# Layer norm handed from stage to stage, no work for absent batches, and sums turned in the product bank: a five-stage transformer kernel on one core

## The edit

Four things are changed.

1. The output tile of the layer norm is one tile shared by all stages (`k.xh`). In its last group each stage also computes stats, mean and norm (D's copy, in C) of the first group of the next stage, and that stage starts at the transposes: `first_is_ready` and `first_rstd_is_ready` raise the semaphores that the removed instructions would have raised. At the heads of B, C and E `act_full` stands behind the first weight's rounding, and in B `dve_rest` stands ahead of the rest of Wq.
2. Nothing is computed for the absent batch: in A, B and D its values, turns, projections and evacuations are skipped, semaphores are raised instead, and the fills and padding rows are gone.
3. In D all four transposes of the sums go to bank PJ, right behind the first scores of the batch, with one evacuation on ACT at `m = 0`; the keys' product waits for it. DVE's half is gone. POOL waits for the widened sums (`rce_done`) before it splits the context, adds to the tokens at `m = 2`, and splits the normalised group in two steps, two tiles at a time.
4. In C and E all four norms stand at j = 2, the transposes behind part 3, `act_full` at j = 4; the rounding stays at j = 5.

```diff
 class LN:
+    def first_is_ready(self, dve):
+        for s in (self.stats_done, self.mean_done, self.norm_done):
+            dve.sem_inc(s, GB)
+    def first_rstd_is_ready(self, pool):
+        pool.sem_inc(self.var_done, 1)
+        pool.sem_inc(self.rstd_done, 1)
...
 # A, POOL
-            nc.gpsimd.memset(k.x[:, 1 + B:1 + B + GB, :], 0.0).then_inc(k.pad_set, 1)
-            nc.gpsimd.memset(k.x[:, 0, :], 0.0).then_inc(k.pad_set, 1)
-            nc.gpsimd.memset(P[:, 1, :, :, :].rearrange("p j u n -> p (j u n)"), 0.0).then_inc(init, 1)
-            nc.gpsimd.memset(PT[:, :, :, :].rearrange("p j u n -> p (j u n)"), 0.0).then_inc(init, 1)
-            nc.gpsimd.memset(v[:, GB - 1, :], 0.0).then_inc(init, 1)
 # A, DVE
-            nc.vector.memset(sm[:, 1, :, :].rearrange("p j u -> p (j u)"), 1.0).then_inc(init, 1)
-            dve.wait_ge(init, 4)
-            dve.wait_ge(k.pad_set, 2)
...
-                    if s in (1, 2) and g < NG - 1:
+                    if s == 1 and g == NG - 1:
+                        dve.wait_ge(x_done, X0 + 1 + GB)
+                    if s in (1, 2):
                         ln.dve_stats(nc, dve, g + 1, 2 * s - 2)
 # A, PE
             def tail(i, t, n):
+                if i == 0:
+                    return
...
 # B, ACT
-                if i == 1:
+                if i == 0:
                     ln.act_full(nc, act, 0, (TB[:, 0, :], TB[:, 1, :]))
                     ln.act_round(nc, act, 0)
 # B, PE
-                        values(i - 1, (m - 1) % 4)
+                        if i:
+                            values(i - 1, (m - 1) % 4)
...
-                            project(0)
+                            if t:
+                                project(0)
 # C and E, ACT (head)
+                if i == 0:
+                    ln.act_full(nc, act, 0, TB)
                 if i == (1 if gated else 0):
-                    ln.act_full(nc, act, 0, TB)
                     ln.act_round(nc, act, 0)
 # C and E, DVE
+                    if g == NG - 1 and gated and j == 2:
+                        dve.wait_ge(x_done, 2)
+                        for b in range(GB):
+                            ln.dve_norm(nc, dve, NG, b, norm=False)
-                    if j in (2, 3):
-                        for b in range(2 * j - 4, 2 * j - 2):
+                    if j == 2:
+                        for b in range(GB):
                             ln.dve_norm(nc, dve, g + 1, b)
 # C and E, PE
-                    if j == HT // 2 and g < NG - 1:
+                    if j == HT // 2 - 1 and g < NG - 1:
                         ln.pe_turn(nc, pe, k, g + 1, TB)
 # D, POOL
                         if m == 0 and t < B - 1:
+                            pool.wait_ge(rce_done, t + 1)
                             context_split(t + 1, 1 - b % 2)
...
-                        if m == 3:
-                            x_update(t)
+                        if m == 2 and t > 1:
+                            x_update(t - 1)
 # D, ACT
             def rsums(t):
-                act.wait_ge(rb_mm, 2 * t + 2)
-                nc.scalar.activation(rbs[:, 2 * N:4 * N].rearrange("p (j n) -> p j n", j=2), TB[:, :, SPARE:SPARE + N],
-                                     ACT.Copy).then_inc(rb_act, 1)
+                act.wait_ge(rb_mm, t + 1)
+                act.wait_ge(o_out, t)
+                nc.scalar.activation(rbs[:, :], PJ[:, 0:MT * N], ACT.Copy).then_inc(rb_act, 1)
 # D, DVE
-            dve.wait_ge(v_out, 1)
-            nc.vector.memset(OB[:, 0:MT * N], 0.0).then_inc(init, 1)
...
+                        if g == NG - 1 and b == 0:
+                            if m == 0:
+                                dve.wait_ge(y_out, Y0 + 1 + GB)
+                            ln.dve_stats(nc, dve, 0, m, k.y)
+                            if m == 3:
+                                ln.dve_mean(nc, dve, 0, True)
+                        if g == NG - 1 and b == 1:
+                            ln.dve_norm(nc, dve, NG, m, src=k.y, norm=True, rstd=1)
 # D, PE
-            def rsums(half):
+            def rsums(t):
+                pe.wait_ge(rce_done, t + 1)
+                pe.wait_ge(y_out, t + Y0)
...
                         scores(t, m)
+                        if m == 0 and t:
+                            rsums(t)
...
                 if m == 0:
                     pe.wait_ge(y_out, t + Y0)
+                    pe.wait_ge(rb_act, t + 1)
```

More of the change, by code:

```diff
@@ L110, with __init__ @@
 class LN:
-    def __init__(self, nc, sb, sem, p, src, gain, shift, norm=True):
+    def __init__(self, nc, sb, sem, p, xh, src, gain, shift, norm=True):
         self.src, self.gain, self.shift, self.norm = src, gain, shift, norm
@@ L805, in group @@
                             queries_split(t + 1, (b + 1) % GB, m)
-                        if m == 2:
+                        if m == 2 and t:
                             x_update(t - 1)
-                        if not last and b == 0 and m == 3:
+                        if b == 0 and m == 3:
                             ln.pool_rstd(nc, pool, k, g + 1)
@@ L1303, in _ @@
         def _(dve):
[L1304 to L1306 removed]
+            ln.first_is_ready(dve)
             for i, c in enumerate(parts):
```

248 lines of the change are left out of this document (122 added, 126 removed).

## The computation

```
# block 0 (16 heads of 64; _ln has a gain and a shift)
x = attn(ln(x, g1, b1), ln(x, g1, b1), Wq1, Wk1, Wv1, Wo1, bo1) + x     # stage A
x = attn(ln(x, g2, b2), context, Wq2, Wk2, Wv2, Wo2, bo2) + x           # stage B
h = ln(x, g3, b3) @ Wp + bp;  a, gate = split(h)
x = (a * gelu(gate)) @ Wf + bf + x                                      # stage C
# block 1 (16 heads of 16)
q = x @ Wq + bq;  k = xf @ Wk + bk;  v = xf @ Wv + bv
out = softmax(q*SCALE @ k.T) @ v @ Wo + bo                              # stage D
h = gelu(ln(out, ln_g, ln_b) @ W1 + b1)
out = out + h @ W2 + b2;  return x + out                                # stage E
# attn: softmax over keys of (q @ k.T * scale), times v, then @ Wo + bo
```

## Where the time went without the edit

| what | value |
|---|---|
| median of three runs | 1556.76 us (1553.67 to 1557.21) |
| the profiled execution: its own time, its span | 1555.33 us, 1553.6 us |
| PE busy | 1425.3 us (92% of the span) |
| DVE busy | 965.5 us (62%) |
| ACT busy | 873.3 us (56%) |
| POOL busy | 371.8 us (24%) |

### Profiler output for the unedited kernel

The page is one execution under the profiler, slowest core; times in us unless marked ns, Lnnn a source line. Parts: engine busy times, 40 slices in busy tenths (PEclk is TensorE's granted clock), DMA queues, the critical chain, the costliest instruction groups (busy, mean ns, idle before and its releaser), DMA issues. The chain is left out here.

```text
span 1553.6 us, 30742 instructions
## 1 busy us (share of the span) xinstructions
PE 1425.3 (92%) x12194; PEld 1206.3 (78%) x12194; DVE 965.5 (62%) x1768; ACT 873.3 (56%) x2431; POOL 371.8 (24%) x537
## 2 busy tenths in 40 slices
PE   5999999989999999999999969996989899897697
PEld 4787878768888888888888858995777677775586
DVE  5556474658767776777677754545666756665442
ACT  3455473755555665665566544332767667576454
POOL 2010110042211221112111000004565646462100
PEclk9999999989999999999999969997999999999799
DMA  9000000002000000000000002001000000000000
GB/s 246 9 1 1 1 1 1 1 28 97 9 9 8 14 11 9 9 9 8 9 8 9 1 1 83 1 1 28 14 16 17 17 9 17 16 9 1 1 24 24
DMA packets 25070, 30.30 MB, mean 20 GB/s; under 512 B 1408, under 2 KB 22880, under 8 KB 24672
## 3 DMA queue, kind: packets, MB, share of 16 engines
q1 hardware_dynamic: 24928, 28.33, 6.4%
HBM read 26.49 MB, written 1.84 MB: 18 GB/s over the span
## 5 line engine op out<-in xcount | busy, mean ns | idle before, releaser
L832 ACT ACTIVATE B_probs<-banks,B_neg_max 112x375 f32<-112x375 f32 x256 | 143.5, 574 | 111.3 <-DVE B_neg_max L932 111.3
L1627 ACT ACTIVATE D_probs<-banks,D_neg_max 112x375 f32<-112x375 f32 x256 | 143.5, 573 | 62.7 <-DVE D_neg_max L1722 62.7
L1722 DVE TENSOR_REDUCE D_neg_max<-banks 112x2 f32<-112x750 f32 x128 | 114.1, 933 | 92.9 <-PE banks L1849 92.9
L780 POOL TENSOR_TENSOR B_q_hi<-B_q_group,ones 128x224 fp32r<-128x224 f32 x64 | 36.8, 575 | 407.9 <-PE banks L1041 360.5
L932 DVE TENSOR_REDUCE B_neg_max<-banks 112x2 f32<-112x750 f32 x128 | 114.2, 934 | 28.0 <-PE banks L1041 26.9
L633 PE MATMUL banks<-B_ctxT,B_wk_hi 128*128 128x378 f32 x384 | 115.7, 355 | 1.6 <-issue 1.5
L633 PE MATMUL banks<-B_wv_hi,B_ctxT 128*126 128x512 f32 x288 | 105.9, 421 | 0.0
L1856 PE MATMUL banks<-ident,D_probs 112*126 112x112 f32 x780 | 101.4, 267 | 4.2 <-DVE D_probsT L1727 4.1
L940 DVE TENSOR_SCALAR B_probs<-B_probs,B_rsums 112x375 f32<-112x375 f32 x256 | 102.0, 441 | 4.5
L949 DVE TENSOR_TENSOR B_k_lo<-banks,B_k_hi 128x378 fp32r<-128x378 f32 x128 | 69.9, 548 | 53.0 <-ACT B_k_hi L846 53.0
L1064 PE MATMUL banks<-ident,B_probs 112*126 112x112 f32 x768 | 95.8, 260 | 5.6 <-DVE B_probs L940 4.2
(11 more groups left out here) (332 smaller groups left out, 3931.7 us busy)
## 6 DMA issues: line engine op xcount, KB each, us to landing
ctx<-in_ctx_dram SPq DMA_DIRECT2D x32, 189.0 KB
ctx<-in_ctx_dram SPq DMA_DIRECT2D x32, 92.2 KB
w_stage<-in_L_xattn_Wq_dram SPq DMA_DIRECT2D x2, 1024.0 KB, 7.7
w_stage<-in_L_xattn_Wp_dram SPq DMA_DIRECT2D x1, 2048.0 KB, 8.2
w_stage<-in_L_xattn_W_dram SPq DMA_DIRECT2D x2, 1024.0 KB, 6.3
out_dram<-x_tokens SPq DMA_DIRECT2D x4, 448.0 KB, 3.2
x_tokens<-in_x_dram SPq DMA_DIRECT2D x1, 1344.0 KB, 19.3
w_stage<-in_L_xattn_Wk_dram SPq DMA_DIRECT2D x1, 1024.0 KB, 9.7
```

The source lines that it names most:

```text
L832: nc.scalar.activation(P[:, c, 0:S], SB[0:N, c, 0:S], ACT.Exp, bias=nm[:, c:c + 1], accum_out=sm[:, c:c + 1]).then_inc(exp_done, 1)
L1627: nc.scalar.activation(P[:, m % 2, j, 0:S], SB[0:N, j, 0:S], ACT.Exp, bias=nm[:, m % 2, j:j + 1], accum_out=sm[:, odd, 4 * m + j:4 * m + j ...
L1722: nc.vector.tensor_reduce(nm[:, m % 2, 2 * half:2 * half + 2], SB[0:N, 2 * half:2 * half + 2, 0:S], AX.X, ALU.max, negate=True).then_inc(m ...
```

## On the chip

Faster: a run takes 3.4% less time than it did.

| | before | changed |
|---|---|---|
| median | 1555.8 us (4 runs, 1553.67 to 1557.21) | 1502.24 us (4 runs, 1501.21 to 1503.09) |
| ratio, 95% interval | | 0.9657 (0.964 to 0.9673) |
| the profiled execution: its time, its span | 1555.33 us, 1553.6 us | 1503.09 us, 1501.3 us |

The change is faster by 3.4%, and the time lies 4 us above the forecast of 1498 and inside its range. Where the 52.2 us between the two profiled executions come from can be read by cutting PE's timeline at the same places in both: the first product of k in A, the end of A's last values, first scores and last values of B, first and last product of C, first and last scores of D, first and last product of E (the last product of C and of E is counted until 0.16 behind its start, in both kernels).

What follows compares the result with a forecast made beforehand. PE, busy 92% of the span, was taken to bound the kernel, so only its waits could pay. Terms A -10.3, B -0.3, C -4.4, D -35.1, E -7.3 summed to -57.4: 1498 us, range 1486 to 1512.

Steps and rivals of the forecast that it cites:

- A, head: Start of A: without POOL's fills holding the four norms, the first product of k starts earlier; -4.9 us.
- A, absent batch: A: PE work on the absent batch's values and projections goes; -5.4 us.
- B: B: about 4 us of PE work leaves the first batch, but a context load wait takes it; -0.3 us.
- C and E, heads: Starts of C and E: turns start earlier, C giving back 1.7 to weights work; C -2.9 us, E -4.6.
- C and E, spreading: Inside C and E: waits of L1390 for `hidden_lo` vanish or shrink; -1.5 us in C, -2.7 in E.
- D, head: Start of D: held copies L158 and POOL's fills go (5.0), and PE's wait for bank OB's fill (1.5); -6.5 us.
- D, first batch: D's first batch: first step falls from 6.05 to 4.2 to 4.4, and a projection worth 0.95 goes; -2.8 us.
- D, first steps: First steps of D's batches: eight from 5.23 to 4.4, three from 11.39 to about 5.7; -24.7 us in all.
- the batch's slack of 1.5: D: PE busy 17.84 of 19.30 us in a batch, so standing 0.6 or so at L1863 would be hidden.
- The hold: D, `b = 3` batches: POOL's work delays DVE's widening L1748, up to 4.77 us; its loss and following steps' gain, -18.6 us.
- The rule: VectorE and GpSimd share an exclusive port lock per instruction, issue order deciding; would expose E's new norms in D, giving 1513.
- rival 3: D, t = 13: E's four new norms are held, 4.25 each in place of 0.41; +15.4 us, 1513; chance 0.03.

Runs made afterwards that it cites:

- e5: Changed kernel with POOL's fills kept at the heads of A and D: first product of k at 20.35 us, D's head 24.58 us.
- e11: Changed kernel with B's second context loaded at the stage's start and A's absent-batch semaphores raised at the start of ACT's program: median 1499.44 us, ratio 0.9637.
- e3: Changed kernel with B's second context load issued at the stage's start: median 1500.69 us, ratio 0.9656.
- e4: Kernel before the change with B's second context load issued at the stage's start: B's third step from 9.00 to 8.67 us.
- e6: Changed kernel with C's first group rounded ahead of the second weights part, and E's finished-norm semaphore raised first: C's head 14.19 us, E's with D's tail 22.18.
- e7: Changed kernel with the layer norm inside C and E as before the change: first to last product 128.49 us in C, 93.61 in E.
- the filler: Changed kernel with nine unread turns of the unit matrix on PE in D's first batch, where PE stood idle: second step 4.40 us.
- e9: Kernel before the change with only POOL's addition to the tokens moved to the next batch's second-last step: 1536.15 us in one run.
- e12: e11 with D's sums back in two halves in TB, one evacuated by DVE and one by ACT: median 1499.33 us.
- e2: Changed kernel without three of four sums turns in batches 5, 6 (first steps 4.70, 4.50 us) and three quarters of the widening in 9, 10 (4.58, 4.49).
- e10: Changed kernel with POOL's addition back at batch end, rests as before ahead of batches 7 and 11, no widening wait ahead of 11: 1512.93 us in one run.
- e1: Changed kernel without POOL's widening wait ahead of batches 3 and 11, rests as before ahead of 7 and 11: first steps 6.19, 6.20, 6.21 us.

## Afterwards

### Why the prediction was right, and where it was not

*A, head* (-4.9, measured -4.1). Right in its mechanism: e5 brings the held norms back, and DVE's fill of the sums, which the prediction names as well, accounts for the larger part. What was overlooked is the wait that came next: the first product of q is in PE's order ahead of k's, and it now stood until ACT raised the absent batch's semaphores, which ACT does behind the rounding of all weights (16.43, where the rest of the normalised group was there at 13.58 + 1.15 = 14.73). e11 shows it.

*A, absent batch* (-5.4, measured -5.7). Right by its stretch; no run takes this part out alone.

*B* (-0.3, measured -0.2). Right, and for the reason given: e3 and e4 show that the load took what the second step had gained. That the rest of the 4 us was never to be had was not seen: the steps that lost the work wait for the softmax on DVE and ACT instead.

*C and E, heads* (-2.9 and, with D's tail, -5.7; measured -3.2 and -5.4). The sizes were right. For C the explanation was not: it is not the order of rounding that costs 1.7 (e6 changes it for nothing), but the second part of the weights, for which the first product waits anyway.

*C and E, spreading* (-1.5 and -2.7, measured -2.4 and -3.3). Right, and a little too small; e7 undoes it.

*D, head* (-6.5, measured -7.3). Right. The copies were moved and the fills removed; e5 shows that the first is enough with POOL's fills kept. DVE's fill of bank OB, counted at 1.5, was not put back in any run.

*D, first batch* (-2.8, measured -1.8). The first step came out as said (4.35 against 4.2 to 4.4), but the second was 4.91, at the lower clock. In six of the nine other profiles of kernels with this change and without the filler it is 4.40 and the batch 17.83, which is -2.5. Why it goes one way or the other is open.

*D, first steps* (-24.7, measured -18.9). This is the term that was wrong, twice.

The eight ordinary first steps, 0.8 each but for one, gave 0.3 each on average (-2.3 against -5.6). Two of them, in batches 13 and 14, carry E's stats and norms (5.52 and 5.11, where e9 has 4.74 in both); the other six gave 0.4 each. The step of the prediction that failed is "the evacuation on DVE between two PE turns is gone", so 4.4: it took the length of the neighbouring steps for that of this one. On net the move of the sums was worth nothing here: with the evacuation on DVE the steps are 4.94 and 4.74 (e12), without it 4.99 and 4.79. The turns of the sums were moved ahead of the values and the probabilities' turn, and in that order each wait for the widening is paid (e2). What the steps did gain is the shorter widening (e9, and e10 the other way). The prediction had seen the wait (0.6) and hidden it in the batch's slack of 1.5. But of that slack 0.9 was the old wait itself (12.5 in 14), and 0.4 lies in the third step, where it lies after the change too (windows as above):

```profile
1193.13:1197.53 4.40, 4.00 (x57) 3.15 (x57) 2.55 (x3) 3.70 (x12) 4.32 (x6) 1.00 0.00 0
```

The three steps of fourth batches were to lose 5.7 and lost 5.2, their next steps 0.05 to 0.24 where 0.5 was given. The last batch's was to lose 0.5 and lost nothing (5.96 before, 5.98 after); the three behind fourth batches, counted at nothing, lost 0.2 each. The hold did go, but in this kernel not through what the prediction named, POOL's wait for the widening. The addition to the tokens, whose move the prediction did not price at all, is the cause and the cure (e1, e9, e10). That the forecast of these steps came so near is in part luck; only in part, since with the addition back the wait and the moved rests still take 4.7 of the 5.2 (e10: 6.70 where it was 11.39). With the addition's move alone the step is 5.55, which is the forecast's 5.7; the product bank makes it 6.2, because the wait for the widening and the four turns stand ahead of the keys, for which DVE waits in that step (e12). The sums turned into the product bank are, on net, a loss of about 1.8 us (e12).

*The rule* of the Trainium skill, page "SBUF — State Buffer", section "Who interferes with whom", agrees with e9 and e10: the widening has two inputs in SBUF, POOL's addition reads SBUF, and the one that is issued 0.11 earlier decides. It speaks of one whole instruction; here the loser was held through the instructions that followed as well. The new norms for E took 0.40 to 0.65, not 4.25: rival 3 did not happen.

### What to carry to other kernels

When one instruction is far over its median, look at what the other engine had begun just before it, not only at what runs beside it for longest; moving that one instruction can be the whole cure, and the experiment is a two-line edit. Before a gain in a step is counted as the fall to its neighbours' length, put the moved work in its engine's order and ask who waits behind it: a slack that lies two steps later pays for nothing. Work that is removed from the busiest engine shows only in the steps that it bounds, and then up to the next load; moving that load costs two lines.

### What the runs showed of the hardware beyond that

An instruction of DVE with two inputs in SBUF was held not by one instruction of POOL but by a row of them: 1.18 with one ahead, 2.27 with two, 4.75 with five, against 0.69 alone. It ended 0.54 to 0.55 us behind the last of the row each time; the longest row ended in a pause of POOL of 0.14 us, and that was enough (e10).
